# Decoder layer on one core: mask by tiles, values by parity, rows fetched ahead, biases behind the projection, the experts' second product as f32r products of high and low parts

## The edit

- `c_dn`: w2 is kept as a high and a low part in f32r. ScalarE makes the high part of the hidden values (`c_h`), GpSimd the low part (`c_lo`), and three f32r products with 256 moving columns replace two fp32 products with 128. The result comes out with features on the partitions, so ScalarE copies it (`c_yT`) and TensorE transposes it back before `c_out`.
- `a_s`: each of the two mask products over the whole array becomes two products of 64 x 64 tiles.
- `b_v`: each product takes the columns of one head parity only (64 of 128).
- `c_ct`: a transpose in place of a product with the identity.
- The rows of the next group are fetched into a second buffer `xin`.
- The products of the biases with the projections move from before the first scores to the first `a_pr`, the mask's and the value weights' conversion from ScalarE to VectorE, and the load of `w13` behind the first `b_ln` of the queue.
- All lists of steps and the banks are rewritten; the lag goes from 4 to 5.

```diff
-LAG = 4
+LAG = 5
@@ a_s @@
                 if p == 0 and g == 0:
-                    weights(S[0])
+                    weights_mask()
                 for x in range(2):
-                    mm(S[x][:], identb[:], maskb[:].rearrange("p h k -> p (h k)"), start=True, stop=False,
-                       skip_group_check=True)
+                    for h2 in range(2):
+                        o, q = 64 * (h2 ^ x), slice(64 * h2, 64 * h2 + 64)
+                        mm(S[x][o:o + 64, :], identb[q, q], maskb[q].rearrange("p h k -> p (h k)"),
+                           start=True, stop=False, skip_group_check=True)
@@ b_v @@
+                wcv = wc[:, 2, :].rearrange("p (j h d) -> p h j d", h=2, d=DC)
                 for b in range(NB):
                     for h2 in range(2):
-                        last = mm(bank_of("b_v", 0)[64 * h2:64 * h2 + 64, b * E:(b + 1) * E],
-                                  xcT[:, 1, b * SEQ:(b + 1) * SEQ], wc[:, 2, :], start=True, stop=True)
+                        last = mm(bank_of("b_v", 0)[64 * h2:64 * h2 + 64, b * HE:(b + 1) * HE],
+                                  xcT[:, 1, b * SEQ:(b + 1) * SEQ], wcv[:, h2], start=True, stop=True)
@@ c_ct @@
-                mm(bank_of("c_ct", 0)[:, 0:P], wsel_w[:], ident[:], start=True, stop=True).then_inc(pe_ct, 1)
+                tr(bank_of("c_ct", 0)[:, 0:P], wsel_w[:], ident[:]).then_inc(pe_ct, 1)
@@ c_dn, TensorE @@
-                if c < NC - 1:
-                    pe.wait_ge(pool_h, (NC - 1) * g + c + 1)
-                for t in range(NPAIR):
-                    last = mm(bank_of("c_dn", 0)[:, t * E:(t + 1) * E], HB[(NC * g + c) % 3][0:m, t * P:(t + 1) * P],
-                              w2s[0:m, c, :], start=(c == 0 and t == 0), stop=(c == NC - 1),
-                              skip_group_check=True)
-                last.then_inc(pe_dn, 1)
+                pe.wait_ge(act_h, NC * g + c + 1)
+                mm(o, w2_hi[0:m, c, :], h_hi[(NC * g + c) % 3][0:m, :], start=(c == 0), stop=False, skip_group_check=True)
+                mm(o, w2_lo[0:m, c, :], h_hi[(NC * g + c) % 3][0:m, :], start=False, stop=False, skip_group_check=True)
+                pe.wait_ge(lo_h, NC * g + c + 1)
+                mm(o, w2_hi[0:m, c, :], h_lo[(NC * g + c) % 3][0:m, :], start=False, stop=(c == NC - 1),
+                   skip_group_check=True).then_inc(pe_dn, 1)
+            def c_yT(n, g):
+                for t in range(NPAIR):
+                    last = tr(bank_of("c_yT", 0)[:, t * P:(t + 1) * P], yT[:, t * P:(t + 1) * P], ident[:])
+                last.then_inc(pe_yT, 1)
@@ ScalarE @@
             def c_gu(c, g):
                 if due(NC * g + c - 2):
-                    act.wait_ge(pe_dn, NC * g + c - 2)
+                    act.wait_ge(lo_h, NC * g + c - 2)
+            def c_h(c, g):
+                if c < NC - 1:
+                    act.wait_ge(pool_h, (NC - 1) * g + c + 1)
+                if due(NC * g + c - 2):
+                    act.wait_ge(pe_dn, NC * g + c - 2)
+                copy(h_hi[(NC * g + c) % 3][0:m, :], HB[(NC * g + c) % 3][0:m, :]).then_inc(act_h, 1)
+            def c_yT(n, g):
+                act.wait_ge(pe_dn, NC * (g + 1))
+                copy(yT[:], bank_of("c_dn", 0)[:, 0:TG]).then_inc(free("c_dn", 0), 1)
@@ GpSimd @@
+            def c_lo(c, g):
+                pool.wait_ge(act_h, NC * g + c + 1)
+                nc.gpsimd.tensor_tensor(h_lo[(NC * g + c) % 3][0:m, :], HB[(NC * g + c) % 3][0:m, :], h_hi[(NC * g + c) % 3][0:m, :].bitcast(F32),
+                                        ALU.subtract).then_inc(lo_h, 1)
@@ SyncE @@
             def a_ln(n, g):
-                if due(g):
+                if 1 < g + 1 < GROUPS:
                     sp.wait_ge(ln_xh[0], g)
-                    sp.dma_start(xin[:], x_g[g]).then_inc(s_xin, 16)
+                    sp.dma_start(xin[(g + 1) % 2][:], x_g[g + 1]).then_inc(s_xin[(g + 1) % 2], 16)
@@ biases, TensorE, from the first a_s to the first a_pr @@
-            def weights(o):
+            def weights_proj(oa, ob):
                 pe.wait_ge(dve_wsum, 1)
                 for t in range(2):
-                    mm(o[:, t * E:(t + 1) * E], bvp[0:DH, 0, t, :], wsum_p[:], start=True, stop=True)
+                    mm(oa[:, (1 + t) * E:(2 + t) * E], bvp[0:DH, 0, t, :], wsum_p[:], start=True, stop=True)
                 for t in range(2):
-                    last = mm(o[:, (2 + t) * E:(3 + t) * E], bvp[:, 1, t, :], wc[:, 3, :], start=True, stop=True)
-                last.then_inc(pe_bias, 1)
-                pe.wait_ge(dve_bias, 2)
+                    mm(ob[:, (1 + t) * E:(2 + t) * E], bvp[:, 1, t, :], wc[:, 3, :], start=True, stop=True)
```

More of the change, by code:

```diff
@@ L24 @@
 DC = E // H
+HE = E // 2
 NU = 2 * NPAIR
@@ new lines @@
+        a_qk.2 c_dn.0-4 a_qk.3 c_gu.4-4 a_qk.4 a_qk.5 c_dn.1-4 c_gu.5-4 a_qk.6 c_gu.6-4 a_qk.7 b_pv.0-2
+        a_s.0 b_xT.0-1 c_gu.7-4 c_dn.2-4 c_dn.3-4 c_gu.8-4 c_dn.4-4 a_v.0 c_gu.9-4 c_dn.5-4 c_dn.6-4 a_v.1
+        b_qk.0-1 a_s.1 a_t.0 c_ct.0-3 a_t.1 c_gu.10-4 c_gu.11-4 a_v.2 c_dn.7-4 b_zt.0-2 b_v.0-1 a_pv.0
+        b_s.0-1 a_t.2 c_gu.12-4 a_v.3 c_dn.8-4 b_o.0-2 a_t.3 b_t.0-1 b_zt.1-2 c_dn.9-4 a_pv.1 b_o.1-2
+        b_t.1-1 c_gu.0-3 c_gu.1-3 c_dn.10-4 c_dn.11-4""",
+    "scalar": """
+        a_s.3-1 b_v.0-2 a_zt.0-1 a_zt.1-1 c_h.9-5 a_t.2-1 c_h.10-5 c_gu.12-5 b_s.0-2 a_v.3-1 a_t.3-1
+        b_zt.1-3 b_s.1-2 b_t.0-2 a_zt.2-1 a_zt.3-1 c_h.11-5 c_h.12-5 c_gu.0-4 b_s.2-2 c_gu.1-4 a_xT.0
+        c_h.0-4 c_yT.0-5 b_t.1-2 c_gu.2-4 c_h.1-4 b_s.3-2 a_qk.0 c_xT.0-3 b_t.2-2 c_lg.0-3 c_gu.3-4 a_qk.1
+        c_h.2-4 b_t.3-2 a_qk.2 a_qk.3 a_qk.4 a_qk.5 c_gu.4-4 c_gu.5-4 a_qk.6 c_h.3-4 a_qk.7 c_h.4-4 c_gu.6-4
+        b_xT.0-1 c_gu.7-4 c_h.5-4 c_h.6-4 a_s.0 c_gu.8-4 a_v.0 a_s.1 c_gu.9-4 c_h.7-4 b_qk.0-1 a_v.1
+        c_ct.0-3 a_t.0 c_h.8-4 a_s.2 c_gu.10-4 a_t.1 a_v.2 c_gu.11-4 b_zt.0-2""",
@@ new lines @@
+    "vector": """
+        c_xT.0-4 c_route.0-4 c_gu.3-5 c_route.1-4 c_route.2-4 c_route.3-4 c_route.4-4 b_norm.0-2 c_route.5-4
+        c_gu.4-5 c_route.6-4 c_gu.5-5 b_pv.0-3 c_gu.6-5 c_route.7-4 a_s.0-1 a_s.1-1 a_t.0-1 c_gu.7-5
+        c_gu.8-5 a_t.1-1 c_route.8-4 c_gu.9-5 a_s.2-1 a_s.3-1 c_gu.10-5 a_t.2-1 c_gu.11-5 a_t.3-1 b_s.0-2
+        b_s.1-2 c_gu.12-5 b_o.0-3 a_ln.0 b_s.2-2 b_o.1-3 a_norm.0 c_ln.0-3 c_gu.0-4 a_xT.0 c_gu.1-4 b_s.3-2
+        c_norm.0-3 c_gu.2-4 a_pr.0-1 a_pr.1-1 b_ln.0-1 c_out.0-5""",
@@ L74 @@
+        c_lo.0-4 c_lo.1-4 a_s.0-1""",
 }
@@ new lines @@
+        a_qk.3.4 a_qk.4.4 a_qk.5.4 a_qk.6.4 a_qk.7.4 c_dn.0.0 c_dn.1.0 c_gu.5.0 c_gu.6.0 b_pv.0.2 a_s.0.4
+        b_xT.0.3 c_dn.2.0 a_v.0.4 c_dn.3.0 c_gu.7.0 c_gu.8.0 a_v.1.4 c_gu.9.0 c_dn.4.0 c_dn.5.0 b_qk.0.3
+        a_s.1.4 a_t.0.4 c_ct.0.1 a_t.1.4 a_v.2.4 c_gu.10.0 c_gu.11.0 b_zt.0.2 c_dn.6.0 c_dn.7.0 b_v.0.3
+        a_pv.0.4 b_s.0.3 a_t.2.4 c_gu.12.0 a_v.3.4 c_dn.8.0 b_o.0.2 a_t.3.4 b_zt.1.2 b_t.0.3 c_dn.9.0
+        a_pv.1.4 b_o.1.2 b_t.1.3 c_gu.0.1 c_gu.1.1 c_dn.10.0 c_dn.11.0""",
+    "scalar": """
+        a_xT.0.0 a_qk.0.0 a_qk.1.0 a_qk.2.0 a_qk.3.0 a_qk.4.0 a_qk.5.0 a_qk.6.0 a_qk.7.0 a_s.0.0 a_v.0.0
+        a_s.1.0 a_v.1.0 a_t.0.0 a_t.1.0 a_s.2.0 a_s.3.0 a_zt.0.0 a_zt.1.0 a_v.2.0 a_v.3.0 a_t.2.0 a_t.3.0
+        a_xT.0.1 a_zt.2.0 a_zt.3.0 a_qk.0.1 a_qk.1.1 a_qk.2.1 a_qk.3.1 a_qk.4.1 a_qk.5.1 a_qk.6.1 a_qk.7.1
+        b_xT.0.0 a_v.0.1 a_s.0.1 a_s.1.1 b_qk.0.0 a_v.1.1 a_t.0.1 a_t.1.1 a_s.2.1 a_s.3.1 a_v.2.1 b_v.0.0
+        a_zt.0.1 a_zt.1.1 a_t.2.1 a_v.3.1 b_s.0.0 a_t.3.1 b_s.1.0 b_t.0.0 a_zt.2.1 a_zt.3.1 b_s.2.0 a_xT.0.2
+        b_s.3.0 b_t.1.0 b_t.2.0 a_qk.0.2 b_t.3.0 a_qk.1.2 a_qk.2.2 a_qk.3.2 a_qk.4.2 a_qk.5.2 a_qk.6.2
+        a_qk.7.2 b_xT.0.1 a_s.0.2 a_v.0.2 a_v.1.2 a_s.1.2 b_qk.0.1 a_t.0.2 a_t.1.2 a_s.2.2 b_zt.0.0 a_v.2.2
+        a_s.3.2 b_v.0.1 a_zt.0.2 a_zt.1.2 a_t.2.2 b_s.0.1 a_v.3.2 a_t.3.2 b_s.1.1 b_zt.1.0 a_zt.2.2 b_s.2.1
+        a_zt.3.2 b_t.0.1 b_t.1.1 b_t.2.1 a_xT.0.3 b_s.3.1 c_xT.0.0 c_lg.0.0 a_qk.0.3 a_qk.1.3 a_qk.2.3
+        b_t.3.1 a_qk.3.3 a_qk.4.3 a_qk.5.3 a_qk.6.3 a_qk.7.3 b_xT.0.2 a_s.0.3 a_v.0.3 a_s.1.3 c_ct.0.0
+        b_qk.0.2 a_t.0.3 a_v.1.3 a_t.1.3 a_s.2.3 a_s.3.3 a_v.2.3 b_zt.0.1 b_v.0.2 a_zt.0.3 a_zt.1.3 a_t.2.3
+        a_v.3.3 b_s.0.2 a_t.3.3 b_s.1.2 b_t.0.2 b_zt.1.1 a_zt.2.3 b_s.2.2 c_gu.0.0 a_zt.3.3 c_gu.1.0
+        c_gu.2.0 b_t.1.2 a_xT.0.4 b_t.2.2 c_h.0.0 c_h.1.0 b_s.3.2 b_t.3.2 c_xT.0.1 c_gu.3.0 c_gu.4.0
+        c_lg.0.1 a_qk.0.4 a_qk.1.4 a_qk.2.4 a_qk.3.4 a_qk.4.4 c_h.2.0 a_qk.5.4 c_h.3.0 c_gu.5.0 a_qk.6.4
+        a_qk.7.4 c_h.4.0 c_gu.6.0 b_xT.0.3 c_h.5.0 c_h.6.0 a_v.0.4 a_s.0.4 c_gu.7.0 c_gu.8.0 c_gu.9.0
+        a_s.1.4 b_qk.0.3 a_v.1.4 c_h.7.0 c_h.8.0 a_t.0.4 c_ct.0.1 a_s.2.4 c_gu.10.0 a_v.2.4 b_zt.0.2
+        c_gu.11.0 a_t.1.4""",
@@ L137 @@
+    "gpsimd": """
+        a_ln.0.0 a_ln.0.1 a_t.0.0 a_t.1.0 a_t.2.0 a_t.3.0 a_s.0.0 b_ln.0.0 a_t.0.1 a_t.1.1 b_kbd.0.0
+        b_kbd.1.0 a_t.2.1 a_t.3.1 b_xT.0.0 a_ln.0.2 a_ln.0.3 a_s.0.1 a_s.0.2 b_ln.0.1 a_t.0.2 a_t.1.2
```

(117 more changed lines are left out.)

378 lines of the change are left out of this document (152 added, 226 removed), and 8 rows, old and new, of the table BANKS.

## The program it belongs to

```python
x = x + attn(layernorm(x), Wq, bq, Wk, bk, Wv, bv, proj)        # 16 heads of 64, causal, E = 128
x = x + xattn(layernorm(x), ctx, ...)                            # 16 heads of 8, with biases
x = x + ffn(layernorm(x), ...)                                   # 16 experts of 96, top 4 of 2 groups, one shared
# x, ctx: (64, 64, 128) float32
g = einsum('nh,eih->nei', x, w1); u = einsum('nh,eih->nei', x, w3)
hact = silu(g) * u * combine[:, :, None]
y = einsum('nei,ehi->nh', hact, w2)                              # the experts' second product
shared = einsum('ni,hi->nh', silu(x @ ws1.T) * (x @ ws3.T), ws2)
```

## The kernel as it stood

| | |
|---|---|
| Median of 3 runs | 782.53 us |
| Profiled execution, its own time | 781.26 us |
| Span of its profile | 779.2 us |
| Mean granted TensorE clock | 0.99 |
| PE busy | 734.3 us (94%) |
| PEld (weight loads) busy | 667.3 us (86%) |
| VectorE busy | 619.5 us (80%) |
| ScalarE busy | 441.6 us (57%) |
| GpSimd busy | 302.3 us (39%) |
| PE busy in 0 to 20, 20 to 40, 40 to 60 us | 11.15, 14.43, 17.48 us |
| PE busy in 300 to 620 us | 312.45 of 320 us |
| PE busy in 700 to 740, 740 to 780 us | 34.48, 32.47 us |

### Profiler output for the unedited kernel

The page is one execution under the profiler, slowest core; times in us unless marked ns, Lnnn a source line. Parts: engine busy times, 40 slices in busy tenths (PEclk is TensorE's granted clock), DMA queues, the critical chain, the costliest instruction groups (busy, mean ns, idle before and its releaser), DMA issues.

```text
span 779.2 us, 27174 instructions
## 1 busy us (share of the span) xinstructions
PE 734.3 (94%) x10900; PEld 667.3 (86%) x10932; DVE 619.5 (80%) x1736; ACT 441.6 (57%) x1080; POOL 302.3 (39%) x413
## 2 busy tenths in 40 slices
PE   5689999999999999999999999999999999998897
PEld 5477787989899898989989898998989998997786
DVE  4646688787987979798797969879787879888985
ACT  5376777555656655565665556566466556734222
POOL 1213414262533426253343625434361623543344
PEclk9899999999999999999999999999999999999999
DMA  9310210313113040312303031130402213211232
GB/s 207 128 29 10 35 13 19 91 23 84 43 50 77 17 95 17 88 39 55 71 20 94 16 85 43 56 70 17 107 6 77 56 48 76 74 28 60 58 99 74
DMA packets 124525, 45.88 MB, mean 59 GB/s; under 512 B 75248, under 2 KB 123504, under 8 KB 124272
## 3 DMA queue, kind: packets, MB, share of 16 engines
q1 hardware_dynamic: 124400, 44.14, 23.6%
HBM read 39.65 MB, written 4.46 MB: 57 GB/s over the span
## 4 chain that ended last, share of the span: by engine, by line
PE 57%; DVE 21%; issue 6%; ACT 5%; DMA 4%; SPq 4%; POOL 3%; POOLq 0%; DVEq 0%; ACTq 0%
PE PS L634 7%; PE PS L743 6%; PE PS L554 6%; PE PS L556 5%; PE PS L555 5%; PE PS L624 4%; PE PS L694 4%; DVE HB L1169 3%; PE PS L681 3%; DVE HB L1171 3%; PE PS L610 3%; SPq L517 3%; DVE mxA L1016 2%; PE PS L672 2%; ACT QT L822 2%
## 5 line engine op out<-in xcount | busy, mean ns | idle before, releaser
L1267 POOL TENSOR_TENSOR HB<-HB,CB 128x256 f32<-128x256 f32 x192 | 140.4, 739 | 227.5 <-DVE HB L1171 160.1
L925 ACT ACTIVATE HB<-PS 128x256 f32<-128x256 f32 (+1 forms) x208 | 78.9, 388 | 116.8 <-PE PS L743 81.0
L743 PE MATMUL PS<-w2s,HB 128*128 128x128 f32 (+1 forms) x832 | 123.1, 282 | 4.5 <-POOL HB L1267 4.2
L554 PE MATMUL PS<-x_hi,w_hi 128*128 128x256 f32 (+1 forms) x416 | 125.9, 303 | 0.3 <-DVE DA L1020 0.2
L743 PEld LDWEIGHTS PS<-w2s,HB 128*128 128x128 f32 (+1 forms) x832 | 107.1, 191 | 16.4 <-POOL HB L1267 8.0
L556 PE MATMUL PS<-x_lo,w_hi 128*128 128x256 f32 (+1 forms) x416 | 117.2, 282 | 0.0
L555 PE MATMUL PS<-x_hi,w_lo 128*128 128x256 f32 (+1 forms) x416 | 117.0, 281 | 0.0
L1169 DVE SCALAR_TENSOR_TENSOR HB<-HB,PS 128x256 f32<-128x256 f32 (+1 forms) x208 | 85.1, 409 | 27.8 <-ACT HB L925 27.2
L1171 DVE SCALAR_TENSOR_TENSOR HB<-PS,HB 128x256 f32<-128x256 f32 (+1 forms) x208 | 88.2, 424 | 7.2
L1287 POOL TENSOR_TENSOR DA<-DA,rA 128x512 f32<-128x512 f32 x64 | 67.8, 1066 | 59.9 <-DVE rA L1039 59.7
L1248 POOL TENSOR_TENSOR rs<-ve,half 128x2 f32<-128x2 f32 x48 | 33.4, 696 | 137.8 <-DVE ve L990 137.4
(11 more groups left out here) (136 smaller groups left out, 1653.0 us busy)
## 6 DMA issues: line engine op xcount, KB each, us to landing
CB<-comb_dram SPq DMA_DIRECT2D x128, 96.0 KB, 2.6
CB<-comb_dram SPq DMA_DIRECT2D x128, 64.0 KB, 2.6
CB<-comb_dram SPq DMA_DIRECT2D x128, 32.0 KB, 2.4
xin<-in_x SPq DMA_DIRECT2D x16, 128.0 KB
xres<-in_x_hba SPq DMA_DIRECT2D x32, 64.0 KB, 2.4
cin<-in_ctx SPq DMA_DIRECT2D x16, 128.0 KB
z_dram<-zc SPq DMA_DIRECT2D x32, 64.0 KB, 3.2
zr<-z_dram SPq DMA_DIRECT2D x32, 64.0 KB, 2.2
```

The source lines that it names most:

```text
L554: mm(o, w_hi, x_hi, start=True, stop=False)
L743: last = mm(bank_of("c_dn", 0)[:, t * E:(t + 1) * E], HB[(NC * g + c) % 3][0:m, t * P:(t + 1) * P], w2s[0:m, c, :], start=(c == 0 and t == ...
L925: func(HB[(NC * g + c) % 3][0:m, :], bank_of("c_gu", c)[0:m, 0:TG], ACT.Tanh, scale=0.5)\
L1267: nc.gpsimd.tensor_tensor(HB[(NC * g + c) % 3][:], HB[(NC * g + c) % 3][:], CB[:, c, :], ALU.mult)\
```

## Measured

The edit saved 3.1% of the run time.

The kernel takes 759.01 us (758.04 to 760.67) against 782.85 us for the kernel before in the same runs: a ratio of 0.9693, 95% interval 0.9657 to 0.9729, or 24.0 us saved. The profiled execution has a span of 756.3 us, where the one before has 779.2.

The account below looks back on a forecast made before the run. The prediction took TensorE, busy 734 of 779 us, to bound the kernel. It summed 782.5 - 32.5 (TensorE's work) - 5.5 (start) + 7 (last two groups) + 5 (waits) to about 756 us, range 742 to 771.

Parts of the forecast that it names:

- shorter products: On TensorE, over the whole run: the rewritten products and transposes together were to take 32 to 33 us less.
- the start: Before the first scores: the wait for the projection weights' sum and the bias products move behind, 5 to 6 us less.
- the tail: In the last two groups, only experts left: GpSimd's 1.48 us a chunk exceeds TensorE's 1.1, costing about 7 us.
- more waits: Whole run: VectorE, unchanged at 619 us, nears its limit in a shorter run; more TensorE waits show, about 5 us.
- TensorE bounds this kernel, so what shortens its instructions shortens the run: Whole kernel: TensorE is busy 734 of 779 us, packed almost without a gap through the middle, so shorter instructions shorten the run.
- The second product: Experts' second product on TensorE: 0.46 us a chunk becomes about 0.36, about 19 us less; result transposes add about 3.5.
- Mask, values and combine product: On TensorE: mask as quadrant products an estimated 7 us less, values by parity 8 less, one-pass combine transpose 2 less.
- The strongest way to the other side: Ring of three buffers, held through ScalarE's copy and GpSimd's pass, starves TensorE every group: about 795 us; slower had chance 0.05.

## Afterwards

### Why the prediction came close, and which of its steps failed

The measured time, 759.0 us, lies 3 us above the forecast of 756, but the sum got there with errors that cancel, and that is luck. The forecast took 32.5 us off for shorter products and put 6.5 back for the start, the tail and more waits together. Measured, the shorter products are worth 20.5 us, by putting all of them back at once, and the rest is a gain of 3.5 us.

**The main cause of the outcome.** A group in the middle of the kernel takes 42.8 us instead of 45.5, because TensorE's products became shorter and, at the same time, what had held the period at 45.5 was taken away. With the mask, values and combine edits alone in the old kernel, 3.2 us were saved and the period stayed at 45.5: these shorter products alone do not shorten it. With all products of before put back into the new kernel, the period is 44.3 us: of the 24 us that nine periods gained, 10.5 came with all the rest of the change and 13.5 with the shorter products on top of it. Over the whole run that rest alone saved only 3.5 us, because from the start of group 15 on it makes the run 14.1 us longer. The three edits that saved 3.2 us in the old lists of steps are worth 14.5 in the new ones (11.4 with the experts' second product in fp32, as in the old kernel).

**"TensorE bounds this kernel, so what shortens its instructions shortens the run" failed for the kernel before.** TensorE was busy 400 of 410 us in the middle, and that was read as the limit. The chain that ended last said otherwise: 57% PE and 21% DVE, with one stretch of some 15 us in each period on ScalarE and VectorE, at whose end TensorE waited 0.8 to 0.9 us in eight groups. These short waits are most of what the period has beyond TensorE's own work: with all products of before in the new lists, where TensorE has no wait in the middle, a group takes 44.3 us, 1.2 below the old period. The sentence holds in the new lists, where TensorE's waits in the middle are 0.4 us in nine groups. The Trainium skill, "Perfetto Trace Analysis", section "Identifying the Most-Contended Engine", says to optimize first the engine with the highest occupancy, with weight loads as a measure for TensorE. This case differs: PE was busy 98% of the middle and its weight loads 90%, both the highest, and shortening its work alone saved 3.2 us.

**What opened the loop was counted as nothing.** The forecast gave the rows fetched ahead and the new lists no term. Fetching the rows ahead, added to the old kernel with the three short edits, saved 6.6 us more and took the period from 45.5 to 44.8 us. Which of the other reorderings took the rest of the wait away was not separated, and neither the new lists without the second buffer nor the f32r products in the old lists were tried.

**The second product was mis-sized.** The forecast was 19 us less, with 3.5 back for the transposes: 15.5. Put back alone, TensorE's part cost 9.1 us. The forecast's prices were 0.46 us a chunk in fp32 and 0.36 in f32r, with a switch of type of 0.09 in either case. In the middle of the new lists the fp32 products cost 0.45 with the switch, because they often stand in pairs and pay it once for two, and the f32r products 0.38 with theirs: 0.07 us a chunk, an estimated 14.6 us in 208 chunks. The transposes take back an estimated 4.4 (0.27 us in each of 16 groups).

**Mask, values and combine product** were forecast at 17 us together and cost 14.5 when put back. That step held, in the new lists. Its parts missed a little to either side: by starts in the middle the mask gained 0.58 us a group, 9.3 in 16 groups where 7 were forecast, and the values 0.41, 6.6 where 8 were. The 12.4 us that the mask's price was taken from are of 32 records, and the program issues 64 of these products.

**The start** was forecast 5.5 us shorter. The wait of 4.0 us for the sum of the projection weights is gone, and the first product of group 1 comes 7.7 us earlier. With all products of before put back it comes 7.7 us earlier too, but group 5 only 2.5, so most of this gain does not last while the pipeline fills.

**The tail** was forecast 7 us longer, because GpSimd's second pass would set the pace. From the last group's first gate product to the end it is 9.5 us longer, but for the greater part for another reason: the output of group 13 stood in the queue behind the routing weights of group 15, and VectorE stood 4.5 us for its buffer. Sending it earlier took 5.2 us off this stretch and saved 4.1 in the run; leaving out GpSimd's pass took off 1.7 and saved 2.3, which is within the intervals.

**"VectorE comes nearer to its limit, and more of TensorE's waits will show: about 5 us"** came close in number and failed in its reason. VectorE was busy 83% of the middle before and 89% after, but TensorE's waits there fell from 8.4 to 0.4 us in nine groups. Over the whole run its waits for VectorE rose from 18.6 to 22.7 us; the rise is behind the start of group 14 (2.1 to 12.9), and the longest of these waits, 4.1 us, is that of the output in the queue. The strongest way to the other side, a ring of buffers that starves TensorE in every group, did not occur: without the second pass the period is 42.76 us, with it 42.84.

### What to carry to other kernels

- A busy engine with short waits that come back once in every period can be held by a loop that is barely longer than its own work. Follow the chain over one period before pricing a cut: if it leaves the engine for a long stretch, that loop has to be shortened too. Here the cut alone left the period at 45.5 us.
- When a change shortens work and reorders it, try each alone and both together. Here each alone was worth about 3 us and both 24. Read the stretches as well as the total: everything but the shorter products had made the middle 10.5 us shorter, and the last groups hid it.
- In a queue in program order, look at the last groups by themselves: one output behind a later group's write and two dozen loads cost 4.1 us.

### What the runs showed of the hardware

TensorE's granted clock fell twice in the tail of the kernel after. Stretches of its last 50 us (stretch, length; busy time of PE, PEld, DVE, ACT, POOL; granted clock, share of DMA, GB/s):

```profile
714.20:719.60 5.40, 5.32 (x25) 5.32 (x26) 3.60 (x12) 2.08 (x7) 4.01 (x6) 0.50 0.00 0
719.60:734.40 14.80, 12.76 (x96) 11.46 (x96) 8.08 (x20) 8.18 (x23) 13.64 (x21) 0.99 0.33 89
734.40:738.90 4.50, 0.40 (x2) 0.20 (x2) 0.49 (x2) 0.40 (x1) 0.63 (x1) 0.77 0.32 96
738.90:743.50 4.60, 4.60 (x21) 4.60 (x22) 2.37 (x6) 1.43 (x5) 3.12 (x5) 0.50 0.12 30
```

The first fall comes behind waits of 3.4 and 1.4 us, the second behind one of 4.1 us. There the products run at 0.50, that is 1.2 instead of 2.4 GHz, for 4.6 us, each 0.21 us behind the last instead of 0.12. So the wait cost TensorE about 2 us more than its own length: an estimate, 4.6 us of work at 0.21 a product that would take 2.6 at 0.12.

A switch from fp32 to f32r costs the first f32r product 0.09 us (0.21 to the next start instead of 0.12); four tile products of the mask take 0.24 us together, where two products over the whole array take 0.53 (1.06 us a group, in two places).
